# Finishing the attention of an edge pair chunk by chunk in a two-layer graph network

### Which function is being tuned?

```python
h = relu(layernorm(x))                       # and inside the first layer, normalized again
q, k, v = x_norm @ Wq.T + bq, x_norm @ Wk.T + bk, x_norm @ Wv.T + bv
dk, dv = silu(edge_attr @ Wdk.T + bdk), silu(edge_attr @ Wdv.T + bdv)
attn = silu(sum(q[dst] * k[src] * dk, axis=1)) * cosine_cutoff(edge_weight)
msg = v[src] * dv * attn[:, None]
out = segment_sum(msg, dst) @ Wo.T + bo
x = x + (h + out)
...                                          # second layer: gcn convolution and two-layer head
```

### What was edited?

On VectorE the attention's product with the cutoff and the message are issued for each chunk by itself: for the first chunk in the middle of the step, behind the comparison of destinations, for the second at the head of the next step. On ScalarE the Silu of the attention is likewise split, and each part put behind a copy of turned rows. On TensorE the turning of the next pair's first rows (L1227) is put ahead of the output products (L1285) instead of behind them.

```diff
@@ -700,7 +700,7 @@
                 return t[(slice(None), bass.ds(k.value(0, 2), 2), *i)]
 
             def messages(s):
-                a, g, z, m = s.back(1), s.back(2), s.back(3), s.back(4)
+                a, g, z, m, f = s.back(1), s.back(2), s.back(3), s.back(4), s.back(5)
                 if a.within(EP):
                     q = a.slot(2)
                     dve.wait_ge(m_x[q], a.turns(2, 64))
@@ -723,6 +723,19 @@
                     dve.tensor_tensor_reduce(junk[i][:, :], bank[:, 4 + 3 * i, 0:D], KD[i][:, :], 1.0, 0.0,
                                              ALU.mult, ALU.add, at[m.slot(2)][:, i:i + 1]).then_inc(m_at, 1)
 
+                def message(k, i):
+                    q = k.slot(2)
+                    dve.wait_ge(m_sa, k.value(0, 2) + i + 1)
+                    dve.tensor_tensor(aa[q][:, i:i + 1], sa[q][:, i:i + 1], cut[:, bass.ds(k.value(0, 2) + i, 1)],
+                                      ALU.mult).then_inc(m_aa, 1)
+                    dve.wait_ge(m_aa, k.value(0, 2) + i + 1)
+                    if k.past(1):
+                        dve.wait_ge(m_S, k.value(0))
+                    dve.scalar_tensor_tensor(MSG[i][:, :], bank[:, 2 + i, D:2 * D], aa[q][:, i:i + 1],
+                                             DS[i][:, D:2 * D], ALU.mult, ALU.mult).then_inc(m_msg, 1)
+
+                if f.within(EP):
+                    message(f, 1)
                 if m.within(EP):
                     key(0)
                 if z.within(EP):
@@ -766,6 +779,7 @@
                         ins = dve.tensor_scalar(EQ[i][q][:, :], row_d[q][:, 0:(i + 1) * P],
                                                 dst_f[:, bass.ds(m.value(0, 2) + i, 1)], None, ALU.is_equal)
                     ins.then_inc(m_eq, 1)
+                    message(m, 0)
                 if g.within(EP):
                     q = g.slot(2)
                     dve.wait_ge(m_h, g.value(1))
@@ -805,15 +819,6 @@
                     q = m.slot(2)
                     dve.wait_ge(m_fst, m.value(1))
                     dve.tensor_tensor(pair_of(sidx, m), fst[q][:, :], dump_f[:, 0:2], ALU.add).then_inc(m_idx, 1)
-
-                    dve.wait_ge(m_sa, m.value(1))
-                    dve.tensor_tensor(aa[q][:, :], sa[q][:, :], pair_of(cut, m), ALU.mult).then_inc(m_aa, 1)
-                    dve.wait_ge(m_aa, m.value(1))
-                    if m.past(1):
-                        dve.wait_ge(m_S, m.value(0))
-                    for i in range(2):
-                        dve.scalar_tensor_tensor(MSG[i][:, :], bank[:, 2 + i, D:2 * D], aa[q][:, i:i + 1],
-                                                 DS[i][:, D:2 * D], ALU.mult, ALU.mult).then_inc(m_msg, 1)
                 if s.reg is None and 1 <= s.off <= 3:
                     at0 = HOT_LOOPS + HOT_STEP * (s.off - 1)
                     for k in range(at0, min(at0 + HOT_STEP, EC)):
@@ -1024,8 +1029,16 @@
                     act.activation(zT[i][:, :, :].rearrange("p a e -> p (a e)"), bank[:, 0, :],
                                    ACT.Copy).then_inc(m_zT, 1)
 
+                def attended(k, i):
+                    act.wait_ge(m_at, k.value(0, 2) + i + 1)
+                    if k.past(2):
+                        act.wait_ge(m_aa, k.value(-2, 2) + i + 1)
+                    act.activation(sa[k.slot(2)][:, i:i + 1], at[k.slot(2)][:, i:i + 1], ACT.Silu).then_inc(m_sa, 1)
+
                 if s.back(4).within(EP):
                     turned(0)
+                if s.back(5).within(EP):
+                    attended(s.back(5), 1)
                 k = s.back(7)
                 if k.within(EP):
                     act.wait_ge(m_U, k.value(1))
@@ -1057,6 +1070,7 @@
 
                 if s.back(4).within(EP):
                     turned(1)
+                    attended(s.back(4), 0)
                 if s.back(3).within(EP):
                     scaled(0)
                     scaled(1)
@@ -1083,12 +1097,6 @@
                         act.wait_ge(m_U, k.value(-1))
                     act.activation(ST[k.slot(2)][:, :, :, :].rearrange("p a k e -> p (a k e)"), bank[:, 5, :],
                                    ACT.Copy).then_inc(m_ST, 1)
-                k = s.back(4)
-                if k.within(EP):
-                    act.wait_ge(m_at, k.value(1, 2))
-                    if k.past(2):
-                        act.wait_ge(m_aa, k.value(-1))
-                    act.activation(sa[k.slot(2)][:, :], at[k.slot(2)][:, :], ACT.Silu).then_inc(m_sa, 1)
 
             run_steps(act, EP, MESSAGE_STEPS, 2, 2, messages)
 
@@ -1273,6 +1281,8 @@
                     ins.then_inc(m_S, 1)
                 if m.within(EP):
                     project(1)
+                if t.within(EP):
+                    turn(t, 0)
                 if u.within(EP):
 
                     pe.wait_ge(m_ST, u.value(1))
@@ -1285,8 +1295,6 @@
                             ins = pe.matmul(bank[:, 6, i * D:(i + 1) * D], ST[u.slot(2)][:, i, c, :], wo_t[:, c, :],
                                             start=(c == 0), stop=(c == KC - 1))
                     ins.then_inc(m_U, 1)
-                if t.within(EP):
-                    turn(t, 0)
 
             run_steps(pe, EP, MESSAGE_STEPS, 2, 2, messages)
```

### Where does the old version spend its time?

One profiled execution on the slowest core, in us unless ns is written; L12 is line 12 of the kernel. 1 busy time (PEld: TensorE's weight loads), 2 busy tenths in 40 slices (PEclk: granted clock), 3 DMA queues, 4 the chain that ended last, 5 costly groups with the idle time before them and its releaser, 6 DMA issues.

```text
span 1867.3 us, 29386 instructions
## 1 busy us (share of the span) xinstructions
PE 1629.1 (87%) x6406; PEld 1099.9 (59%) x6406; DVE 1412.2 (76%) x5503; ACT 1119.3 (60%) x2092; POOL 1227.1 (66%) x864
## 2 busy tenths in 40 slices
PE   8788999999999967676675169999999999999998
PEld 4355666666666635454454046666666666666666
DVE  7986777777777639777776497888888888888873
ACT  0155555556666522222222378889889889989984
POOL 3246777777777646888887765666666666666650
PEclk9999999999999987878777679999999999999999
DMA  9997666666666655555556678999999999999981
GB/s 370 419 415 244 175 175 174 174 174 175 177 177 185 195 136 115 118 111 108 113 115 126 136 200 248 255 266 271 269 268 268 267 270 267 267 268 269 274 230 75
DMA packets 148023, 398.67 MB, mean 214 GB/s; under 512 B 20144, under 2 KB 56756, under 8 KB 147974
## 3 DMA queue, kind: packets, MB, share of 16 engines
q1 hardware_dynamic: 89830, 280.18, 43.8%
q0 software_dynamic: 56416, 115.46, 32.8%
q10 hardware_dynamic: 1728, 2.50, 0.4%
HBM read 217.84 MB, written 180.23 MB: 213 GB/s over the span
## 4 chain that ended last, share of the span: by engine, by line
PE 27%; POOL 25%; issue 13%; DMA 11%; DVE 10%; ACT 7%; another core or an unknown queue 4%; SPq 3%; ACTq 0%; DVEq 0%; POOLq 0%
POOL sums_dram L488 9%; DMA out_dram<-cg 8%; PE bank L1361 6%; PE bank L1350 6%; POOL kept L578 6%; PE bank L1246 4%; POOL cg L492 4%; POOL b_rs L484 4%; ACT z L1054 4%; DVE cg L958 3%; PE bank L1178 2%; PE bank L1253 2%; PE bank L1340 2%; SPq L394 1%
## 5 line engine op out<-in xcount | busy, mean ns | idle before, releaser
L1350 PE MATMUL bank<-kept,w 128*128 128x512 f32 x784 | 355.4, 596 | 0.0
L1361 PE MATMUL bank<-w_sb,kept 128*128 128x256 f32 x1568 | 354.3, 379 | 0.0
L578 POOL TENSOR_TENSOR kept<-kept 128x1024 f32<-128x1024 f32 x98 | 232.4, 2371 | 183.4 <-DVE cg L958 183.4
L1361 PEld LDWEIGHTS bank<-w_sb,kept 128*128 128x128 f32 x1568 | 297.9, 190 | 81.9 <-issue 46.4
L488 POOL DMA_INDIRECT sums_dram<-ub,sidx x148 | 244.1, 1649 | 91.3 <-issue 42.3
L1314 PE MATMUL bank<-cg,en 128*128 128x256 f32 x386 | 132.8, 489 | 124.7 <-issue 80.6
L484 POOL TENSOR_TENSOR b_rs<-b_ve,minus_half 128x8 f32<-128x8 f32 x102 | 210.5, 2064 | 28.7 <-DVE b_ve L975 28.7
L1350 PEld LDWEIGHTS bank<-kept,w 128*128 128x128 f32 x784 | 142.6, 192 | 142.3 <-issue 142.3
L1145 ACT ACTIVATE kept<-kept,b_nb,b_rs 128x256 f32<-128x256 f32 x392 | 202.2, 588 | 21.9 <-DVE b_nb L948 21.9
L1246 PE MATMUL bank<-qkv_w,zT 128*128 128x512 f32 x392 | 192.0, 612 | 21.4 <-DVE msg L815 18.0
L1135 ACT ACTIVATE kept<-kept,b_nb,b_rs 128x256 f32<-128x256 f32 x392 | 202.2, 589 | 12.5 <-DVE b_nb L948 12.5
(11 more groups left out here) (172 smaller groups left out, 3260.3 us busy)
## 6 DMA issues: line engine op xcount, KB each, us to landing
sums_dram<-cg SPq DMA_DIRECT2D x196, 512.0 KB
kept<-in_x_dram SPq DMA_DIRECT2D x97, 512.0 KB, 5.7
kept<-sums_dram POOLq DMA_DIRECT2D x97, 512.0 KB, 9.8
cg<-sums_dram SPq DMA_DIRECT2D x97, 512.0 KB, 8.7
out_dram<-cg SPq DMA_DIRECT2D x97, 512.0 KB, 9.8
row_d<-in_dst_dram SPq DMA_DIRECT2D x49, 128.0 KB
row_k<-keys_dram SPq DMA_DIRECT2D x24, 256.0 KB
row_s<-in_src_dram SPq DMA_DIRECT2D x24, 256.0 KB
```

What stands on the lines that cost most here:

```text
L578: pool.tensor_tensor(X1[k.slot(8)], X[k.slot(4)], H[k.slot(2)], ALU.add).then_inc(g_xh, 1)
L1350: ins = pe.matmul(bank[:, 2 + m, :], w01[:, c, m * P:(m + 1) * P], hT[k.slot(2)][:, c * GN:(c + 1) * GN], start=(c == 0), stop=(c == KC - 1))
L1361: ins = pe.matmul(to, rT[k.slot(2)][:, c * GN + j * P:c * GN + (j + 1) * P], w2_sb[:, c, :], start=False, stop=(c == KC - 1), skip_group_c ...
```

### How fast was the old version?

| what | before |
|---|---|
| median time | 1850.17 us |
| the profiled execution's own time | 1868.97 us |
| its span | 1867.3 us |
| TensorE busy (weight loads apart) | 1629.1 us, 87% |
| VectorE busy | 1412.2 us, 76% |
| ScalarE busy | 1119.3 us, 60% |
| GpSimd busy | 1227.1 us, 66% |
| messages of the first edge stage, first and last start | 111.2 us and 670.2 us |

### Faster or slower?

The kernel needs nearly the same time, 0.34% less.

With the change the kernel takes 1843.28 us (median of six runs, 1840.49 to 1846.21) against 1850.59 us before (six runs too). The ratio is 0.9966 with an interval from 0.9951 to 0.9981: some 7 us faster, a good third of the 19 us forecast.

A forecast was written before the change was run, and what follows sets the result against it. TensorE, nearly always busy, was taken to set the step in the first layer's edge stage of 49 pairs. Of 18 to 26 us winnable, 19 us was likely: 1850 - 19 = 1831 us, range 1821 to 1846.

The forecast's parts named there:

- The step that failed: First layer's edge stage: TensorE's first-chunk projection waits for both messages, made last in VectorE's step; 18 to 26 us winnable.
- The step that was right but had no price: First layer's edge stage: turning next pair's rows ahead of output products lets ScalarE's copy run under them; no size given.
- The limit that GpSimd was to set on the gain: Edge stage: a step shortened by half a microsecond uses about half of GpSimd's 1.12 us variance wait; may bind.
- The rival: Edge stage: VectorE's two new ScalarE waits delay variances, 0.3 us a step net, 15 us, giving 1865 us; slower: 0.08.

### Why was the prediction wrong in its size?

The forecast was 1831 us, 19 us won; 1843.28 us was measured, 7 us won. The side was right, and the range of 1821 to 1846 us held the time. The main cause of the outcome is that the turning of the next pair's rows was moved ahead of the output products: with this move alone the kernel takes 1843.46 us (ratio 0.9960), with the attention finished chunk by chunk and the turning left in its place 1852.03 us (1.0011).

- The step that failed: that the messages end last in every step, so that 18 to 26 us could be won by making them early. It was read, line by line correctly, from one profiled execution that took 1868.97 us, 18.8 us more than the median of 1850.17. There ScalarE stood 1.75 us in the mean, 39 times, before the second chunk's Silu of the edge attributes, for something that the trace cannot name, and the messages came late behind it. Profiled again, the unchanged kernel took 1846.94 us, had no such wait, and made its first message 1.5 us before the projection that needs the bank; TensorE's wait for messages before that projection was 1.9 us in all instead of 18.0. And with the messages made early and the turning left where it was, the kernel gained nothing (1852.03 us). The excess was noted ahead of the prediction and put aside, though it was as large as the gain that was forecast.
- The step that was right but had no price: turning the next pair's rows ahead of the output products lets the copy of them run under those products. In the second profile of the unchanged kernel the copy ended last, its rows being the weights of the projection, and a step took 10.99 us; with the turning moved it takes 10.83 us, and no weight load of the projection waits for the copy between 200 and 600 us. The last projection of the stage starts at 640.7 us after the change instead of 647.5 us: 6.8 us, against 7.3 us measured for the whole kernel.
- The limit that GpSimd was to set on the gain came near but does not hold the step. Between 200 and 600 us of the unchanged kernel's second profile it waited 14.0 us in 36 steps for the variances, after the change not at all, so that profile alone shows no time to spare on it. But with four copies added on ScalarE the changed kernel kept its 10.83 us a step while GpSimd waited 12.6 us in 36 steps. In the profile after, TensorE waits for no other engine in that stretch.
- The rival, that VectorE's new waits on ScalarE delay the variances and make the kernel slower: the waits came, 0.7 us a step with the chunk-by-chunk finish alone, but GpSimd then waited only 0.5 us in all for the variances from 200 to 600 us, and the stage kept its 10.99 us a step. The 0.1% that the kernel with this finish alone took longer is not in this stage and was not traced further.
- What the chunk-by-chunk finish is worth shows only where the second chunk's Silu of the edge attributes is late. With four copies, 1.75 us of ScalarE, put ahead of it the unchanged kernel takes 1857.60 us and the moved turning alone 1857.34 us, while the whole change takes 1844.28 us. This shows the direction of what that first profiled execution lost, 7 us, and not its whole 18.8 us.

The busy share of TensorE could not show the gain. From 480 to 540 us the second profile of the kernel before and the profile after read (busy time of each engine, granted clock, DMA share, GB/s), first before:

```profile
480.00:540.00 60.00, 60.00 (x263) 40.11 (x262) 46.21 (x216) 39.21 (x86) 49.17 (x38) 1.00 0.64 178
```

```profile
480.00:540.00 60.00, 60.00 (x267) 41.26 (x266) 46.22 (x221) 37.54 (x86) 49.97 (x40) 1.00 0.69 195
```

Both say 60.00 of 60 us, since the modelled ends of the matmuls cover the small gaps; the busy time of the weight loads went from 40.11 to 41.26 us. The Trainium skill, in "Perfetto Trace Analysis" under "Identifying the Most-Contended Engine", says that matmul busy time is a poor measure of the room left, and points to the share of peak arithmetic reached and to the busy share of the weight loads. For the second of these the two lines agree.

### What carries over to other kernels?

Hold the profiled execution's own time against the timed median before reading waits from it: an excess as large as the gain that is looked for can be the very wait that is read, and a second profile of the same kernel settles it. A wait named last in one trace says what would help that execution; next to it the slack of the second-latest producer, here a copy whose result is loaded as weights, decides what the change is worth in the others. Where one instruction stream feeds an engine that is full, work whose result passes through another engine belongs ahead of work that nothing near waits for.

### What was not expected of the hardware?

One execution of the kernel before, in which ScalarE stops at the same instruction, the second chunk's Silu of the edge attributes, in 39 steps, by 1.25 to 2.60 us, and which was 18.8 us longer than the median, was not seen again in the profiles of seven further executions, one of them of the same kernel. The last of them stood before the Silu at 613.34 us, and counted back from the last pair that is the last step of the loop; in the steps written out behind the loop there was none, and of those written out ahead of it only the last had one. What ScalarE waited for stays open; no run here could bring the stop itself back, only its effect.
